# Loading the next stage's operands into dead buffers at three stage seams

## The edit

- The ninth folding of queries, whose result nothing reads, is left out; the last turn of cross attention is written out behind a loop of one turn less.
- `wkr` is laid into a tile `shared`, which outlives its stage. Behind the last turn of cross attention the latents of tile 0 are loaded into it, before the last pieces of the output weights. The output product's stage loads x of tile 0 first, then the latents of tile 1, and the gains last.
- The last output product goes by groups of four heads (1, 0, 2, 3), both column halves in each group; each ternary matrix is loaded as soon as the group that lies under it is done.
- In self-attention, `big` outlives the stage: the gate and up weights of block 0 are loaded when the last q, k, v projection is done, and the rounded rows of tiles 0 to 3 when those are stored. The feed-forward stage loads only tiles 4 to 7, and TensorE waits for them at the fourth tile instead of the second. The raw down weights and the turned rows of that stage lie in the last quarter of `big`.

The core of the diff:

```diff
@@ -121,6 +121,33 @@
             eng.dma_start(self.kv[:, u, :, :], a["ctx"][u]).then_inc(self.kv_in[u].sem, 16)
             eng.dma_start(self.w[:, u, :, :, :], a["gate_up"][2 * u:2 * u + 2]
                           .rearrange("m p j i -> p m j i")).then_inc(self.w_in[u].sem, 16)
+
+
+class FeedInputs:
+
+
+    def __init__(self, nc, es, big, gate_up_q, x3_d):
+        halves = big[:, :, :].bitcast(BF16).rearrange("p h d -> p (h d)")
+        self.gu = halves[:, 0:H * D].rearrange("p (m n e) -> p m n e", m=2, n=2 * PPC)
+        self.x3 = halves[:, H * D:H * D * 3 // 2].rearrange("p (t c k) -> p t c k", t=NT, c=JL)
+        self.rest = halves[:, H * D * 3 // 2:2 * H * D]
+        self.gate_up_q, self.x3_d = gate_up_q, x3_d
+        self.gate_in = [Signal(nc, es, f"p5_gate_in{v}", 16) for v in range(2)]
+        self.up_in = [Signal(nc, es, f"p5_up_in{v}", 16) for v in range(2)]
+        self.x3_in = [Signal(nc, es, f"p5_x3_in{k}", 16) for k in range(2)]
+
+    def load_half(self, sp, m, half):
+
+        sg = (self.gate_in, self.up_in)[half][m % 2]
+        sp.dma_start(self.gu[:, m % 2, half:2 * PPC:2, :],
+                     self.gate_up_q[m * 2 * PPC + half:(m + 1) * 2 * PPC:2]
+                     .rearrange("n p e -> p n e")).then_inc(sg.sem, 16)
+
+    def load_tiles(self, sp, part, tiles):
+
+        sp.dma_start(self.x3[:, tiles, :, :],
+                     self.x3_d[tiles].rearrange("t p (c k) -> p t c k", c=JL))\
+            .then_inc(self.x3_in[part].sem, 16)
 
 
 def inverse_root(dve, order, ve, sd):
...
@@ -800,6 +829,10 @@
                                          .rearrange("(t u m) p n -> t u p m n", t=TURNS, u=U)[turn, k],
                                          q[:, :, :, :].rearrange("p m j i -> p m (j i)"))\
                                 .then_inc(q_stored.sem, 16)
+
+                sp.wait_ge(lat_stored.sem, lat_stored.at(1))
+                sp.dma_start(first.wkr.rearrange("p h c -> p (h c)"),
+                             latent_d[0].rearrange("p h t -> p (h t)")).then_inc(wo_in.sem, 16)
                 for k in (2, 3):
                     sp.wait_ge(w_free.sem, w_free.at(U * (TURNS - 1) + k + 1))
                     heads = slice(KEPT + 2 * (k - 2), KEPT + 2 * (k - 1))
@@ -1000,7 +1033,7 @@
                 act.wait_ge(end_made.sem, END_OUT)
                 turned_kr(act, 0, 0)
 
-                def steps(turn, first):
+                def steps(turn, first, last=False):
                     for u in range(U):
                         b = U * turn + u
                         turned_kr(act, b + 1, u + 1)
@@ -1019,14 +1052,16 @@
                                 magnitude(act, turn, 2)
                         if u == U - 1:
                             magnitude(act, turn + 1, 0)
-                            folded_queries(act, turn + 1)
+                            if not last:
+                                folded_queries(act, turn + 1)
                         divide(act, b, u)
                         if u == 1:
                             magnitude(act, turn, 3)
 
                 steps(0, True)
-                with act.Fori(1, TURNS) as turn:
+                with act.Fori(1, TURNS - 1) as turn:
                     steps(turn, False)
+                steps(TURNS - 1, False, True)
                 turned_weights(act, B - 1)
                 mixed_context(act, B - 1, U - 1, TURNS)
...
@@ -1123,24 +1158,25 @@
                             mix(pe, b - 1, (u - 1) % U, b + 2)
                             if u == 0:
                                 make_latents(pe, turn - 1)
-                        if u == U - 1:
+                        if u == U - 1 and not last:
 
                             pe.wait_ge(mixed_out.sem, mixed_out.at(CH * b))
                             fold_queries(pe, turn + 1)
 
                 steps(0, True)
-                with pe.Fori(1, TURNS) as turn:
+                with pe.Fori(1, TURNS - 1) as turn:
                     steps(turn, False)
+                steps(TURNS - 1, False, True)
                 mix(pe, B - 1, U - 1, B + 1)
                 make_latents(pe, TURNS - 1)
 def cross_out(nc, es, a, sb, banks, identb, wmean, power, latent_d, x1_d, ternary_d, xq_t, xs,
-              wo, wo_in, tern_in):
+              wo, shared, wo_in, tern_in):
 
 
 
...
@@ -1188,16 +1224,16 @@
             def _(sp):
                 for u in range(2):
                     x1_stored[u].open(sp)
+                sp.dma_start(x[:, 0, :], x_v[0]).then_inc(x_in[0].sem, 16)
+                sp.dma_start(lat[1], latent_d[1]).then_inc(lat_in[1].sem, 16)
+                sp.dma_start(x[:, 1, :], x_v[1]).then_inc(x_in[1].sem, 16)
                 sp.dma_start(gains[:, :, :], a["gains"][:, 0:3, :]).then_inc(fixed_in.sem, 16)
-                for u in range(2):
-                    sp.dma_start(lat[:, u, :, :], latent_d[u]).then_inc(lat_in[u].sem, 16)
-                    sp.dma_start(x[:, u, :], x_v[u]).then_inc(x_in[u].sem, 16)
 
                 def tile(t, u, load):
 
                     if load:
                         sp.wait_ge(out_done.sem, out_done.at(t + 1))
-                        sp.dma_start(lat[:, u, :, :], latent_d[t + 2]).then_inc(lat_in[u].sem, 16)
+                        sp.dma_start(lat[u], latent_d[t + 2]).then_inc(lat_in[u].sem, 16)
                     sp.wait_ge(x1_ready.sem, x1_ready.at(t + 1))
                     sp.dma_start(x1_v[t], x1[:, u, :]).then_inc(x1_stored[u].sem, 16)
                     if load:
@@ -1208,11 +1244,12 @@
                         tile(2 * i + u, u, True)
                 tile(NT - 2, 0, False)
 
-                sp.wait_ge(out_done.sem, out_done.at(NT))
                 for v in range(2):
                     sp.wait_ge(tern_stored[v].sem, tern_stored[v].at(3 * DT // 2))
                 tern_all = matrices(wo)
-                for m in (1, 0, 2):
+                for k, m in enumerate((1, 0, 2)):
+
+                    sp.wait_ge(wo_in.sem, wo_in.at(12 + k))
                     sp.dma_start(tern_all[:, m, :, :], ternary_d[m].rearrange("c p o -> p c o"))\
                         .then_inc(tern_in.sem, 16)
                 tile(NT - 1, 1, False)
...
@@ -1353,15 +1390,18 @@
             def _(pe):
                 out_done.open(pe)
                 turned.open(pe)
-                pe.wait_ge(wo_in.sem, wo_in.at(10))
-
-                def product(u, i, t):
-                    pe.wait_ge(lat_in[u].sem, lat_in[u].at(i + 1))
+                pe.wait_ge(wo_in.sem, wo_in.at(11))
+
+                def product(u, i, t, opening=False):
+                    if u == 1:
+                        pe.wait_ge(lat_in[1].sem, lat_in[1].at(i + 1))
+                    elif not opening:
+                        pe.wait_ge(lat_in[0].sem, lat_in[0].at(i))
 
                     pe.wait_ge(x1_ready.sem, x1_ready.at(t - 1))
                     for hf in range(2):
                         for h in range(H):
-                            ins = pe.matmul(banks[2 * u + hf], lat[:, u, h, :],
+                            ins = pe.matmul(banks[2 * u + hf], lat[u][:, h, :],
                                             wo[:, h, hf * 512:(hf + 1) * 512],
                                             start=h == 0, stop=h == H - 1)
                     ins.then_inc(out_done.sem, 1)
@@ -1377,19 +1417,30 @@
                         ins.then_inc(turned.sem, 1)
 
 
-                product(0, 0, 0)
+                product(0, 0, 0, True)
                 with pe.Fori(0, NT // 2 - 1) as i:
                     product(1, i, 2 * i + 1)
                     turn(2 * i)
                     product(0, i + 1, 2 * i + 2)
                     turn(2 * i + 1)
-                product(1, NT // 2 - 1, NT - 1)
+                pe.wait_ge(lat_in[1].sem, lat_in[1].at(NT // 2))
+                pe.wait_ge(x1_ready.sem, x1_ready.at(NT - 2))
+                for k, group in enumerate((1, 0, 2, 3)):
+
+                    for h in range(4 * group, 4 * group + 4):
+                        for hf in range(2):
+                            ins = pe.matmul(banks[2 + hf], lat[1][:, h, :],
+                                            wo[:, h, hf * 512:(hf + 1) * 512],
+                                            start=k == 0 and h % 4 == 0, stop=k == 3 and h % 4 == 3)
+                    if k < 3:
+                        ins.then_inc(wo_in.sem, 16)
+                ins.then_inc(out_done.sem, 1)
                 turn(NT - 2)
                 turn(NT - 1)
 
 
 def self_attention(nc, es, a, sb, psum, banks, ident, identb, wmean, power, x1_d, x2_d, x3_d, ternary_d,
-                   xq_t, xs, big, tern_in):
+                   xq_t, xs, big, shared, tern_in, early_in):
 
 
 
...
@@ -1489,12 +1540,22 @@
                 sp.dma_start(tern[:, 3, :, :], ternary_d[3].rearrange("c p o -> p c o"))\
                     .then_inc(fixed_in.sem, 16)
                 sp.dma_start(go[:, :], a["gains"][:, 3, :]).then_inc(fixed_in.sem, 16)
-                with sp.Fori(0, NT) as t:
```

(72 more changed lines are left out.)

## The computation

```python
x = x + xattn(layernorm(x), ctx)        # 16 heads; softmax(q_r k_r) over 257 rotated rows, latents, then @ Wo.T
x = x + attn(layernorm(x))              # bitlinear q, k, v, o: int8 rows times ternary weights; 32 x 32 scores a batch
x = x + ffn(layernorm(x))               # mx_linear(silu(gate) * up): rows and weights rounded in blocks of 32
```

## The kernel as it stood

| | before |
|---|---|
| time, median of 3 runs | 1728.21 us (1727.13 to 1733.65) |
| the profiled execution's own time | 1741.63 us |
| its span | 1739.8 us |
| TensorE matmul busy | 1446.0 us (83%) |
| VectorE busy | 1308.2 us (75%) |
| ScalarE busy | 664.8 us (38%) |
| mean DMA rate | 153 GB/s |

### Profiler output for the unedited kernel

The page is one execution under the profiler, slowest core; times in us unless marked ns, Lnnn a source line. Parts: engine busy times, 40 slices in busy tenths (PEclk is TensorE's granted clock), DMA queues, the critical chain, the costliest instruction groups (busy, mean ns, idle before and its releaser), DMA issues. The chain is left out here.

```text
span 1739.8 us, 24521 instructions
## 1 busy us (share of the span) xinstructions
PE 1446.0 (83%) x6774; PEld 883.1 (51%) x6792; DVE 1308.2 (75%) x2483; ACT 664.8 (38%) x1305; POOL 114.9 (7%) x184
## 2 busy tenths in 40 slices
PE   3999976887778778776999994898855899897998
PEld 3995434556566656643444442555532344334554
DVE  5889848999999999991688884688864999997111
ACT  3112445666575666660122222555531222222000
POOL 1000000000000000000000001000001233232000
PEclk8558997899899999887999996999977999988999
DMA  5889974445445446537263626011115431300111
GB/s 191 272 291 359 353 251 164 160 167 184 174 149 204 167 138 224 174 109 277 97 230 136 226 97 241 25 46 46 60 48 212 168 122 60 119 2 24 49 60 60
DMA packets 116250, 266.95 MB, mean 153 GB/s; under 512 B 11056, under 2 KB 40144, under 8 KB 113520
## 3 DMA queue, kind: packets, MB, share of 16 engines
q1 hardware_dynamic: 92016, 191.99, 32.0%
q10 hardware_dynamic: 24192, 74.46, 11.6%
HBM read 201.16 MB, written 58.75 MB: 149 GB/s over the span
## 5 line engine op out<-in xcount | busy, mean ns | idle before, releaser
L2087 PE MATMUL psum<-gu,x 128*128 128x512 bf16 x1024 | 236.5, 396 | 33.4 <-DVE silu L2030 20.5
L1364 PE MATMUL psum<-big,lat 128*128 128x512 f32 x512 | 223.8, 598 | 16.3 <-DMA lat<-latent_d 16.3
L2087 PEld LDWEIGHTS psum<-gu,x 128*128 x1024 | 103.6, 101 | 166.2 <-issue 55.2
L1364 PEld LDWEIGHTS psum<-big,lat 128*128 128x128 f32 x512 | 97.7, 192 | 137.1 <-issue 137.1
L1081 PE MATMUL psum<-at_t,kr 128*128 128x512 f32 x256 | 128.9, 650 | 42.4 <-ACT at_t L966 42.4
L1062 PE MATMUL psum<-kr_t,qs 128*128 128x257 f32 x512 | 117.5, 381 | 7.5 <-ACT qs L926 5.0
L1970 ACT ACTIVATE mid<-mq 128x512 bf16 (+1 forms) x64 | 40.3, 629 | 191.8 <-POOL mq L283 191.8
L658 PE MATMUL psum<-big 128*128 128x512 f32 x256 | 112.4, 602 | 0.8 <-ACT big L580 0.8
L2116 PE MATMUL psum<-down,shared 128*128 128x512 bf16 x512 | 112.2, 381 | 0.2
L1062 PEld LDWEIGHTS psum<-kr_t,qs 128*128 128x128 f32 x512 | 95.6, 190 | 29.9 <-issue 12.7
L1081 PEld LDWEIGHTS psum<-at_t,kr 128*128 128x128 f32 x256 | 49.9, 205 | 102.9 <-issue 96.7
(11 more groups left out here) (185 smaller groups left out, 2671.0 us busy)
## 6 DMA issues: line engine op xcount, KB each, us to landing
w<-in_gate_up SPq DMA_DIRECT2D x18, 1024.0 KB, 5.6
rows<-in_bit_w ACTq DMA_DIRECT2D x32, 512.0 KB, 7.1
big<-in_gate_up SPq DMA_DIRECT2D x16, 1024.0 KB, 8.8
gate_up_q<-q SPq DMA_DIRECT2D x32, 512.0 KB, 3.5
raw<-in_bit_w ACTq DMA_DIRECT2D x32, 512.0 KB, 6.2
gu<-gate_up_q SPq DMA_DIRECT2D x16, 1024.0 KB, 6.4
w<-in_down SPq DMA_DIRECT2D x26, 512.0 KB, 6.3
kv<-in_ctx SPq DMA_DIRECT2D x36, 256.0 KB, 3.2
```

Of the source, the lines that this page charges most:

```text
L1364: ins = pe.matmul(banks[2 * u + hf], lat[:, u, h, :], wo[:, h, hf * 512:(hf + 1) * 512], start=h == 0, stop=h == H - 1)
L2087: ins = pe.matmul(banks[2 * s + half], x3[:, t, c, :], gu[:, v, half:2 * PPC:2, c * P:(c + 1) * P], start=c == 0, stop=c == JL - 1)
```

## Forecast, written ahead of the run

TensorE was taken to bound the stage behind the first seam, VectorE to pace the feed-forward steps. Three separately costed seams, 12 + 0.5 + 8 = 20.5 us, gave 1707.7 us, predicted as 1708, range 1699 to 1719.

## Timing with the edit

New time over old: 0.9904, so faster.

| | before | after |
|---|---|---|
| median of 13 runs each | 1728.34 us | 1712.51 us |
| the profiled execution's own time | 1741.63 us | 1707.32 us |
| its span | 1739.8 us | 1705.3 us |
| TensorE matmul busy | 1446.0 us (83%) | 1418.9 us (83%) |
| VectorE busy | 1308.2 us (75%) | 1308.4 us (77%) |

The ratio is 0.9904 with a 95% interval of 0.9878 to 0.9929: the change is worth 12 to 21 us, 16.6 at the middle (the medians differ by 15.8). It counts the fast runs alone, which leaves out one run of the kernel before that took 7426.42 us.

What follows compares the result with a forecast made beforehand.

Steps and rivals of the forecast that it cites:

- first seam: From cross attention to its output product: first product near 797 instead of 809.25, 12 us sooner, reaching the end.
- third seam: From self-attention to the feed-forward part: 5.8 us at the first matmul, 2 to 3 of the second wait; 8 us.
- second seam: From output product to self-attention: the quantizing chain and clearing of diag end it; 0 to 1 us, summed as 0.5.
- The barrier's 2 us: End of cross attention: without the ninth folding latents move up about 4.5 us, the barrier only about 2 us sooner.
- 1 MB more in flight: End of cross attention: first latents load beside the last output weights, so the barrier comes only about 2 us sooner.
- The strongest way to the other side: Output product: a quarter of 512 matmuls left at 0.77 us, 42 us more, 1750 us; slower by over 0.5% at 0.04.
- The seams' sum: All three stage changes together: 12 + 0.5 + 8 = 20.5 us less, so 1707.7 us.

## Review

### Why the prediction was right

The prediction was 1708 us, 20.5 less; measured were 1712.51 us, 16.6 less by the ratio, within 12 to 21. The main cause: at two of three seams (the places where one stage ends and the next begins) the first matmul of the next stage no longer waits for operands. It follows the stage's first load by 0.35 us instead of 11.16 where the output product begins (first seam), and by 1.25 us instead of 6.21 where the feed-forward part begins (third seam), where a second wait of 3.06 us goes as well. In the traces, counted from the folding of the last turn's queries in cross attention to the end, which leaves out a first stage that scatters by 17 us for reasons of its own, the change takes 18.6 us away. With the feed-forward loads alone put back behind the barrier (the point at which all programs of a stage have ended), 7.9 us of it come back (1720.06 us); with the load of the first latents alone put back, 7.2 come back (1721.6 us); with the ternary loads and the order of the last product put back at the second seam, from the output product to self-attention, nothing does.

Point by point:

- The first seam was put at 12 us: a barrier 2 us sooner, and behind it a first product that waits for no load any more, some 10 us. Measured are 11.05, of which the barrier gave 0.24 and the load 10.81. The total is near because the two errors are small and go against each other. The stage behind, whose products stand back to back on TensorE, passed the gain on.
- The barrier's 2 us were the mis-sized term. The forecast moved the latents up by 4.5 us, because the unused ninth folding's 4.74 us of evictions leave ScalarE, and took 2.5 of them for the 1 MB of loads more in flight. The latents moved up by 6.0 us between the two traces, but the barrier only from 95.24 to 95.00 us behind the folding of the last turn's queries. With the ninth folding put back alone the kernel took 1711.26 us, no more than without it, and the product started 1.5 us later. The folding was not idle in the kernel before: with it left out and the load of the latents still late, the stretch to the first product is 3.6 us shorter. Once the loads come early, the stage ends on the transfers behind VectorE's last rounding instead (the store of the rounded weights, 3 MB of loads and the store of the last latents), and of that gain 1.5 us are left in the trace and none in the timed runs.
- That 1 MB more in flight would hold the barrier back was foreseen, but not how much. The waits of SyncE's queue in the changed kernel (what it waited for, us in total, times, longest) have the stage's end on that store:

```profile
SPq L770 <- DMA latent_d<-cx: 11.2, 1, 11.2
```

  The last output weights land at the same time, about 781.4 us. With that 1 MB fetched inside the last turn instead, the barrier came 12.06 us behind the last store of rounded weights instead of 15.10, and the kernel took 3.3 us less from the last turn to the end, in a single run. The numbers are 10.17 us from the latents' store to the barrier with 3 MB of loads issued some 4 us ahead of it, 7.08 with 2 MB, and 4.44 before, when the 2 MB were issued 9.09 us ahead of the store. The store is issued by ScalarE and the loads by SyncE, and the loads slow the store all the same. This agrees with the Trainium skill, "DMA: Bandwidth & Descriptors", section "Issuing engines are not separate DMA queues", by which the transfers that ScalarE, SyncE or GpSimd start run on the same 16 DMA engines and interleave.
- The second seam was put at 0 to 1 us, because the quantizing chain (a 16.35 us wait) and the clearing of diag (3.51 us) end it. Measured: nothing, with a 16.38 us wait and the same 3.51 us.
- The third seam was put at 8 us, 5.8 for the first matmul and 2 to 3 for the second wait. Measured from the last eviction of turned rows: 4.97 us sooner to the first matmul (9.86 to 4.89), less than 5.8 because it comes 1.25 us behind the stage's first load and not 0.4 as reckoned, and 3.0 us behind it (416.69 to 413.68 to the end), 8.0 in all.
- The strongest way to the other side, output matmuls left at 0.77 us each, did not come: from the first output matmul to the first projection it takes 261.94 us, 261.77 before.

The seams' sum was mis-sized by 2 us of 20.5, and the 18.6 us of the traces lie inside the interval of the timed runs.

### What to carry to other kernels

Prefetching the next stage's first operands into a buffer that the ending stage no longer reads was worth nearly the whole load latency here where only those operands held TensorE up, and nothing where a compute chain ended the seam. Two remedies for the same gap do not add: the early loads alone gave 9.5 us, leaving out dead work alone 3.6, both 11.05. A prefetch that was issued beside the ending stage's last store lengthened that store and with it the barrier, so it is better issued as soon as its buffer is dead (some 3 us in one run here). Compare two profiled executions by marks around the change: spans 34.5 us apart held 18.6 us of the change, and the rest lay ahead of the first part that the change moves.
